# Slice attention on folded weights, with three layer norms moved into the stages that read them

**Profiler page.** One profiled execution on the slowest core, in us unless ns is written; L12 is line 12 of the kernel. 1 busy time (PEld: TensorE's weight loads), 2 busy tenths in 40 slices (PEclk: granted clock), 3 DMA queues, 4 the chain that ended last, 5 costly groups with the idle time before them and its releaser, 6 DMA issues. The chain is left out here.

```text
span 2476.4 us, 42874 instructions
## 1 busy us (share of the span) xinstructions
PE 1935.0 (78%) x12455; PEld 1707.3 (69%) x12456; DVE 1417.8 (57%) x4152; ACT 1094.2 (44%) x2065; POOL 1646.5 (66%) x1434
## 2 busy tenths in 40 slices
PE   2999999999999999994943999980566666661968
PEld 1888888888888888883942989870454544441867
DVE  5566767677776666663835111115655555547973
ACT  1555556565665655652410111110366666651321
POOL 1577888888888888887746777756777777750000
PEclk9999999999999999997955999995778788865988
DMA  7776666666666666665413352333333333370001
GB/s 199 196 174 147 126 136 127 129 141 137 133 141 131 141 137 133 144 132 105 118 43 101 110 154 92 113 105 87 90 106 105 104 104 105 105 81 24 1 10 42
DMA packets 164734, 279.22 MB, mean 113 GB/s; under 512 B 36623, under 2 KB 104444, under 8 KB 164161
## 3 DMA queue, kind: packets, MB, share of 16 engines
q0 software_dynamic: 92320, 142.07, 29.5%
q1 hardware_dynamic: 71441, 134.85, 18.9%
q10 hardware_dynamic: 900, 1.50, 0.3%
HBM read 266.13 MB, written 70.37 MB: 136 GB/s over the span
## 5 line engine op out<-in xcount | busy, mean ns | idle before, releaser
L714 POOL DMA_INDIRECT edge_sums<-edge_agg,edge_slot x316 | 550.6, 1742 | 116.0 <-issue 86.0
L700 POOL DMA_INDIRECT edge_nf<-node_table,edge_node_idx x316 | 330.2, 1045 | 153.0 <-issue 92.9
L1056 POOL DMA_INDIRECT slot_table<-by_src_pair,by_src_row_i x320 | 324.0, 1012 | 138.3 <-issue 91.1
L1894 POOL DMA_INDIRECT att_got<-head_table,att_idx x352 | 337.0, 957 | 112.2 <-issue 85.1
L508 PE MATMUL edge_e_ps<-edge_w_high,edge_hid_low 128*128 128x256 f32 x1264 | 368.4, 291 | 35.6 <-DVE edge_pre L913 20.6
L908 DVE TENSOR_TENSOR edge_hid_low<-edge_whole,edge_hid_high 128x512 fp32r<-128x512 f32 x316 | 216.5, 691 | 300.2 <-ACT edge_hid_high L848 299.7
L509 PE MATMUL edge_e_ps<-edge_w_low,edge_hid_high 128*128 128x256 f32 x1264 | 352.4, 279 | 0.0
L510 PE MATMUL edge_e_ps<-edge_w_high,edge_hid_high 128*128 128x256 f32 x1264 | 352.1, 279 | 0.0
L508 PEld LDWEIGHTS edge_e_ps<-edge_w_high,edge_hid_low 128*128 128x128 f32 x1264 | 239.8, 190 | 56.0 <-DVE edge_hid_low L908 29.9
L508 PE MATMUL edge_h_ps<-edge_eat_high,edge_w_low 128*128 128x512 f32 x632 | 252.2, 399 | 24.8 <-DVE edge_eat_low L904 24.0
L862 ACT ACTIVATE edge_agg<-edge_s_ps 128x1024 f32<-128x1024 f32 x79 | 81.1, 1026 | 392.6 <-PE edge_s_ps L788 389.1
(11 more groups left out here) (338 smaller groups left out, 3758.0 us busy)
## 6 DMA issues: line engine op xcount, KB each, us to landing
moe_w<-in_L_ffn_w_dram SPq DMA_DIRECT2D x162, 512.0 KB
edge_ea<-in_edge_attr_dram SPq DMA_DIRECT2D x77, 448.0 KB
edge_dst_row<-dst_rows SPq DMA_DIRECT2D x79, 256.0 KB, 4.7
routed<-moe_out SPq DMA_DIRECT2D x54, 128.0 KB
att_got<-head_table,att_idx POOLq DMA_INDIRECT x352
edge_sums<-edge_zeros SPq DMA_DIRECT2D x8, 640.0 KB
slot_table<-by_src_pair,by_src_row_i POOLq DMA_INDIRECT x320
edge_nf<-node_table,edge_node_idx POOLq DMA_INDIRECT x316
```

What stands on the lines that cost most here:

```text
L700: pool.indirect_dma_start(nf[u][:, j, :], None, m.node_table[:, :], bass.IndirectOffsetOnAxis(ap=node_idx[u][:, j:j + 1], axis=0)).then_in ...
L714: pool.indirect_dma_start(m.sums[k][:, :], bass.IndirectOffsetOnAxis(ap=slot[u][:, j:j + 1], axis=0), agg[u][:, j, :], None, compute_op=AL ...
L1056: pool.indirect_dma_start(m.slot_table[:, :], bass.IndirectOffsetOnAxis(ap=self.row_i[:, c:c + 1], axis=0), self.pair[:, c, :], None).then ...
L1894: pool.indirect_dma_start(got[v][:, j, :], None, m.head_table[:, :], bass.IndirectOffsetOnAxis(ap=idx[v][:, j:j + 1], axis=0)).then_inc(la ...
```

**Starting point.**

| what | us |
|---|---|
| time, median of 3 runs (2476.51 to 2483.12) | 2477.59 |
| the profiled execution's own time | 2478.1 |
| its span in the profile | 2476.4 |
| TensorE matmul busy | 1935.0 |
| VectorE busy | 1417.8 |
| ScalarE busy | 1094.2 |
| GpSimd busy | 1646.5 |
| last write of x by graph attention ends | 2255.2 |
| first tile of the slice loop on VectorE | 2290.8 |
| slice tokens copied out | 2393.7 |
| last add to x | 2473.7 |

**Reference program.**

```python
def _layernorm(x, axis=-1, eps=1e-05):
    m = jnp.mean(x, axis=axis, keepdims=True)
    v = jnp.var(x, axis=axis, keepdims=True)
    return (x - m) / jnp.sqrt(v + eps)
...
    fx_mid = (x @ W_fx + b_fx).reshape(B, N, H, D).transpose(0, 2, 1, 3)
    x_mid = (x @ W_x + b_x).reshape(B, N, H, D).transpose(0, 2, 1, 3)
    temp = jnp.clip(temperature, 0.1, 5.0)
    slice_weights = jax.nn.softmax((x_mid @ W_slice + b_slice) / temp, axis=-1)
    slice_norm = slice_weights.sum(axis=2)
    slice_token = jnp.einsum('bhnc,bhng->bhgc', fx_mid, slice_weights)
    slice_token = slice_token / (slice_norm[..., None] + 1e-05)
    q = slice_token @ W_q
    k = slice_token @ W_k
    v = slice_token @ W_v
    attn = jax.nn.softmax(jnp.einsum('bhgc,bhkc->bhgk', q, k) * SCALE, axis=-1)
    out_slice = jnp.einsum('bhgk,bhkc->bhgc', attn, v)
    out_x = jnp.einsum('bhgc,bhng->bhnc', out_slice, slice_weights)
    out_x = out_x.transpose(0, 2, 1, 3).reshape(B, N, INNER)
    return out_x @ W_out + b_out
...
x = x + _L0_gnn_ref(_layernorm(x, axis=-1), ...)
x = x + _L0_ffn_ref(_layernorm(x, axis=-1)[None], ...)[0]
x = x + _L1_gnn_ref(_layernorm(x, axis=-1), ..., edge_index, 2500)
x = x + _L1_ffn_ref(_layernorm(x, axis=-1)[None], ...)[0]
```

**Change tried.** Six weight products are formed ahead, in the block that combines the experts' outputs: W_x times the scaled W_slice, its bias row, W_q times W_k transposed, and W_v times W_out. The load and split of the slice stage's weights go there too. In the slice stage one product of the rows with the folded weight gives the logits, with the bias as a matmul of two rows; b_fx is added to the summed tokens, b_out by GpSimd. The products, rows and weights have two to four buffers, and the softmax of a tile is finished after the next has been begun. The attention between slices uses the folded weights, and 14 of the 20 transposes of the slice weights are put between its matmuls. Second, third and fourth layer norm become part of the blocks that read them, with a semaphore for each tile. The placing constants 7 and 18 become one of 25.

```diff
...
+class LayerNorm:
+    def normalise(self, dve):
+        for t in range(TILES):
+            last = dve.bn_aggr(self.mv[:, t, :], self.m.stats[:, t, :])
+        self.m.steps.link(last)
+        dve.tensor_scalar(self.var[:], self.mv[:, :, 1], LN_EPS, None, ALU.add).then_inc(self.m.var_ready, 1)
+        dve.wait_ge(self.m.std_ready, self.turn)
+        self.m.steps.link(dve.reciprocal(self.rstd[:], self.std[:]))
+        for t in range(TILES):
+            dve.tensor_scalar(self.y[:, t, :], self.x[:, t, :], self.mv[:, t, 0:1], self.rstd[:, t:t + 1],
+                              ALU.subtract, ALU.mult).then_inc(self.normed, 1)
...
+def turn_own_rows(nc, pe, m, n, t_ps, turned_in, turned, norm):
+    pe.wait_ge(norm.normed, (n + 1) * ST)
...
+                norm.normalise(dve)
...
+class SliceWeights:
...
+    def multiply(self, pe, ident):
+        pe.wait_ge(self.landed, self.LOADS)
+        for p in range(PAIRS):
+            for k in range(KD):
+                pe.transpose(self.t_ps[:, p, k * P:(k + 1) * P], self.wx[:, k, p * P:(p + 1) * P], ident[:])
+        for n in range(3):
+            last = pe.transpose(self.s_ps[:, n, :], self.qkv[:, n, :], ident[:])
+        last.then_inc(self.turned, 1)
+        pe.wait_ge(self.turned_in, 2)
+        pe.wait_ge(self.scaled_ready, 1)
+        for k in range(KD):
+            for p in range(PAIRS):
+                pe.matmul(self.xs_ps[:, k, p * P:(p + 1) * P], self.wx_t[:, p, k * P:(k + 1) * P], self.scaled[:, p, :], start=True, stop=True)
+        for p in range(PAIRS):
+            last = pe.matmul(self.b_ps[0:1, p * P:(p + 1) * P], self.bx[:, p:p + 1], self.scaled[:, p, :], start=True, stop=True)
+        last.then_inc(self.products_up, 1)
+        pe.matmul(self.s_ps[:, 3, :], self.qkv_t[:, 0, :], self.qkv_t[:, 1, :], start=True, stop=True)
+        for p in range(PAIRS):
+            last = pe.matmul(self.vo_ps[:, p, :], self.qkv_t[:, 2, :], self.wo[:, p, :], start=True, stop=True)
+        last.then_inc(self.products_up, 1)
+    def copy(self, act):
+        act.wait_ge(self.turned, 1)
+        act.activation(self.wx_t[:], self.t_ps[:], ACT.Copy).then_inc(self.turned_in, 1)
+        act.activation(self.qkv_t[:], self.s_ps[:, 0:3, :], ACT.Copy).then_inc(self.turned_in, 1)
+        act.activation(self.f_high[:], self.wf[:], ACT.Copy).then_inc(self.high_ready, 1)
+        act.wait_ge(self.products_up, 1)
+        act.activation(self.xs_high[:], self.xs_ps[:], ACT.Copy).then_inc(self.high_ready, 1)
+        act.wait_ge(self.products_up, 2)
+        act.activation(self.qk[:], self.s_ps[:, 3, :], ACT.Copy, scale=SA_D ** -0.5)
+        act.activation(self.vo[:], self.vo_ps[:], ACT.Copy)
...
+    def split(self, dve, chain):
+        dve.wait_ge(self.scaled_ready, 1)
+        dve.wait_ge(self.products_up, 1)
+        chain.link(dve.tensor_tensor(self.bias[:], self.bias[:], self.b_ps[0:1, :], ALU.add))
+        chain.link(dve.tensor_copy(self.bias_rows[0:1, :], self.bias[:]))
+        dve.tensor_tensor(self.bias_low[:], self.bias[:], self.bias_rows[0:1, :].bitcast(F32), ALU.subtract).then_inc(self.low_ready, 1)
+        dve.wait_ge(self.high_ready, 1)
+        dve.tensor_tensor(self.f_low[:], self.wf[:], self.f_high[:].bitcast(F32), ALU.subtract)
+        dve.wait_ge(self.high_ready, 2)
+        dve.tensor_tensor(self.xs_low[:], self.xs_ps[:], self.xs_high[:].bitcast(F32), ALU.subtract)
...
+                slices.zero(dve)
                 for n, (k, t) in enumerate(items):
+                    if n == len(items) // 2:
+                        slices.scale(dve, m.steps)
+                    if n == len(items) * 3 // 4:
+                        slices.split(dve, m.steps)
...
+                def logits(tile):
+                    u, nodes = tile // ST % 2, slice(tile % ST * LANES, (tile % ST + 1) * LANES)
+                    pe.wait_ge(low_ready, tile // ST + 1)
+                    if tile >= 2:
+                        pe.wait_ge(shifted, tile - 1)
                     for k in range(KD):
+                        split_product(nc.tensor, lg_ps[tile % 2][0:LANES, :], (zth[u][:, k, nodes], ztl[u][:, k, nodes]),
+                                      (sw.xs_high[:, k, :], sw.xs_low[:, k, :]), start=k == 0, stop=False)
+                    nc.tensor.matmul(lg_ps[tile % 2][0:LANES, :], sw.one_rows[:], sw.bias_rows[:], start=False, stop=True).then_inc(logits_up, 1)
+                def features(tile):
+                    u, nodes = tile // ST % 2, slice(tile % ST * LANES, (tile % ST + 1) * LANES)
+                    if tile >= 2:
+                        pe.wait_ge(fx_ready, tile - 1)
+                    for k in range(KD):
+                        last = split_product(nc.tensor, fx_ps[tile % 2][0:LANES, :], (zth[u][:, k, nodes], ztl[u][:, k, nodes]),
+                                             (sw.f_high[:, k, :], sw.f_low[:, k, :]), start=k == 0, stop=k == KD - 1)
                     last.then_inc(fx_up, 1)
+                def sum_tokens(tile):
                     pe.wait_ge(fx_ready, tile + 1)
                     pe.wait_ge(w_ready, tile + 1)
                     for p in range(PAIRS):
+                        last = nc.tensor.matmul(tokens_of(p), s.weights[:, tile, p * P:(p + 1) * P], fx[tile % FX][:, p, :],
+                                                start=False, stop=tile == TILES - 1 and p % 2 == 1)
                     last.then_inc(summed, 1)
...
+                turn_rows(0)
+                zero_tokens()
+                for tile in range(TILES):
+                    if tile % ST == 0 and tile // ST + 1 < STEPS:
+                        turn_rows(tile // ST + 1)
+                    logits(tile)
+                    features(tile)
+                    if tile >= 2:
+                        sum_tokens(tile - 2)
+                sum_tokens(TILES - 2)
+                sum_tokens(TILES - 1)
...
+                    nc.vector.tensor_tensor(ztl[n % 2][:], t_ps[n % 2][:, :, 0:SW], zth[n % 2][:].bitcast(F32), ALU.subtract).then_inc(low_ready, 1)
+                def shift(tile):
                     dve.wait_ge(logits_up, tile + 1)
+                    if tile >= 1:
+                        dve.wait_ge(shifted, tile)
+                    nc.vector.tensor_reduce(big[:], by_head(lg_ps[tile % 2][0:LANES, :]), AX_X, ALU.max).then_inc(chain_s, 1)
+                    dve.wait_ge(chain_s, begun_steps(tile) + 1)
+                    if tile >= 2:
                         dve.wait_ge(w_ready, tile - 1)
+                    nc.vector.tensor_tensor(by_head(lg[tile % 2][:]), by_head(lg_ps[tile % 2][0:LANES, :]),
+                                            big[:].unsqueeze(2).to_broadcast(heads), ALU.subtract).then_inc(shifted, 1)
+                def normalise(tile):
                     dve.wait_ge(exp_ready, tile + 1)
+                    if tile >= 1:
                         dve.wait_ge(w_ready, tile)
+                    at = begun_steps(min(tile + 1, TILES - 1)) + 1
+                    nc.vector.tensor_reduce(total[:], by_head(lg[tile % 2][:]), AX_X, ALU.add).then_inc(chain_s, 1)
+                    dve.wait_ge(chain_s, at + 1)
                     nc.vector.reciprocal(total[:], total[:]).then_inc(chain_s, 1)
+                    dve.wait_ge(chain_s, at + 2)
+                    nc.vector.tensor_tensor(by_head(s.weights[:, tile, :]), by_head(lg[tile % 2][:]),
+                                            total[:].unsqueeze(2).to_broadcast(heads), ALU.mult).then_inc(w_ready, 1)
...
+class WeightTurns:
...
+    def turn(self, pe, tile):
+        if tile >= 2:
+            pe.wait_ge(self.kept, tile - 1)
+        for p in range(PAIRS):
+            last = pe.transpose(self.t_ps[tile % 2][:, p, 0:LANES], self.s.weights[:, tile, p * P:(p + 1) * P], self.m.ident[0:LANES, 0:LANES])
+        last.then_inc(self.up, 1)
+    def keep(self, act, tile):
+        act.wait_ge(self.up, tile + 1)
+        act.activation(self.turned[:, tile, :, :], self.t_ps[tile % 2][:, :, 0:LANES], ACT.Copy).then_inc(self.kept, 1)
+TURNED_EARLY = (3, 2, 2, 5, 2)
...
+                turn_some(0)
                 pe.wait_ge(tok_ready, 1)
+                turn_pairs(ps[0], tok)
+                turn_some(1)
                 pe.wait_ge(taken, 1)
+                pairwise(ps[1], lambda p: sw.qk[:], lambda p: tok_t[:, p, :])
+                pairwise(wide_ps, lambda p: tok_t[:, p, :], lambda p: sw.vo[:, p, :])
+                pe.wait_ge(taken, 2)
+                pairwise(ps[2], lambda p: q_t[:, p, :], lambda p: tok_t[:, p, :])
+                turn_some(2)
+                turn_some(3)
+                pe.wait_ge(exp_ready, 1)
+                turn_pairs(ps[0], at)
+                turn_some(4)
                 pe.wait_ge(taken, 3)
+                pe.wait_ge(v_ready, 1)
+                pairwise(wide_ps, lambda p: at_t[:, p, :], lambda p: v[:, p, :])
...
+                for t in range(TILES):
+                    if early + t < TILES:
+                        turns.turn(pe, early + t)
```

(151 more changed lines are left out.)

405 lines of the change are left out of this document (177 added, 228 removed).

**Predicted.** VectorE was taken to bound the slice loop, then TensorE after the change. Savings of 21 + 16 + 11 + 10 + 8 - 2 = 64 us, less 4 for fill and drain, gave 2418 us, range 2402 to 2436.

**Effect.** Faster: a run takes 2.6% less time than it did.

The changed kernel takes 2415.39 us (median; 2411.93 to 2416.96) against 2477.56 for the one before, a ratio of 0.9744 with a 95% interval of 0.9729 to 0.976: 62 us faster. The profiled execution's span goes from 2476.4 to 2414.9 us.

| stretch | before, us | after, us | saved |
|---|---|---|---|
| start to the second norm's first aggregate | 1254.2 | 1250.2 | 3.9 |
| second norm and gate logits | 35.2 | 27.9 | 7.2 |
| from there to the third norm (experts, combine) | 431.0 | 433.5 | -2.5 |
| third norm to the end of graph attention | 535.5 | 532.5 | 3.1 |
| fourth norm's statistics to the first logits | 36.3 | 18.9 | 17.4 |

What follows compares the result with a forecast made beforehand.

Steps and rivals of the forecast that it cites:

- Ahead of the loop: Fourth norm's end to first step, 19.6 us: all but some 3 move into the expert combine; 16 saved, perhaps 2 given back.
- Second and third norm: Second norm, overlapped with gate steps that keep VectorE waiting, gives 6 us; third about 2, since GpSimd's placings end little sooner.
- Token stage: No 9.4 us TensorE wait for W_out, fewer products and copies, small cost for inserted transposes: 11 of 31 us saved.
- Last stage: Loses its 5.5 us bias add and most transposes; at 1.73 us a tile, about 38 us instead of 48.
- Slice loop: VectorE's pace of 5.05 us a tile gives way to TensorE's; twenty tiles take 80 us instead of 101, 21 saved.
- 4.0 us a tile: TensorE's time in the slice loop: 13 products at an estimated 0.22 us in sequence, plus token sums and transposes.
- fill and drain: Pipeline fill and drain: 4 us taken off the summed saving of 64 us.
- The slower side: TensorE-bound slice loop at half clock, 8 us a tile, about 2498 us; slower by over 0.3% had chance 0.02.

**Why the prediction was right, and where it was not.**

The main cause of the 62 us: work of the slice block that stood in line moved to where engines had time, and the rest of the gain is shorter stages. The largest piece is the stretch ahead of the slice loop, 17.4 us, and there the place of the preparation of the slice weights decides. With the loads and weight products put back ahead of the slice stage, as a block of their own, the kernel took 2436.86 us, 1.05% of the old time or 26 us above the changed kernel (ratios to the kernel before 0.9849 and 0.9744); the block itself was 24.4 us long. Hidden beside the gathers of the combine it costs 2.5 us there, by the stretch from the gate logits to the third norm (431.0 to 433.5 us; over all profiles 429.7 to 431.0 without the preparation and 431.6 to 434.7 with it). The folding, the weight products formed ahead, pays because it is hidden: in line it made the way from graph attention to the first logits 45.0 us long, against 36.9 in the kernel before and 19.4 in the changed one, and the loop that it serves got only 8.5 us shorter. In the loop the folding, the moved biases and the added buffers act together; no run separates them.

- **Ahead of the loop, forecast 16 us less and 2 given back.** Right in size: 17.4 and 2.5. The forecast took the stretch for loads, splits and first products, all but 3 us of which would move. By the trace 10.2 us of it were the wait for the loads and the splits; the other 7 go with the first transposes, which now run beneath the fourth norm, and with a shorter chain to the first logits. No run prices these apart.
- **Second and third norm, forecast 6 and 2.** Right, a little low: 7.2 and 3.1 by the traces, and 9.5 us when they alone were changed (2464.01 against 2473.49). The third gives less because GpSimd's 25 placings fill that stage, 0.96 to 0.99 us each at first and up to 2.09 while VectorE works on the head rows: counted from the norm's first aggregate, VectorE began on the head rows after 11.2 us instead of 16.6, but the first gather behind that stage came only 2.8 us sooner.
- **Token stage, forecast 11.** Right, a little low: 13.1 of 31.3. The forecast put 9.4 of it down to the wait for W_out, but the tokens were ready only 5.6 us before W_out landed. TensorE's first transposes of the tokens come 6.1 us sooner after the slice tokens (2.5 us instead of 8.6), and the chain behind them, with two products and some copies fewer, is 7.0 us shorter. This is read from the two traces; no run puts the load back alone.
- **Last stage, forecast 10.** Right: 10.5, from 2.16 to 1.73 us for a tile without transposes, and no bias pass ahead. One step of the reasoning was incomplete: the early transposes are worth more as a head start than as work moved. With no tile transposed ahead of the last stage the kernel lost 28 us, since each tile then waits for its own transposes and copy (3.1 us a tile); with one tile transposed ahead, the last stage was 7.1 us longer.
- **Slice loop, forecast 21.** The mechanism was right, TensorE took over from VectorE; the size was not: 8.5. The term at fault is that of 4.0 us a tile, which measured 4.5, 10 us over 20 tiles. Its 13 products had been priced alike at 0.22 us. Twelve took 0.23; the thirteenth, the bias of two rows, cost 0.62 and so 0.4 of the 0.5 us: without it a step of two tiles took 7.8 us instead of 9.0, and with its rows padded by zeros to 128 it took 8.2. The rest of the miss is the loop before: reckoned as twenty times 5.05 us, 101, it took 98.7 between the marks that give 90.2 after. The clock at its start cost little: TensorE, busy 3.7 of the 15 us ahead of the loop, ran its products 0.43 us apart, at 1.2 GHz, the lower of its two levels, from 2262 to 2267 us (granted clock 0.50), and the first four tiles took 18.6 us where four later ones take 18.0.
- **What made up for it.** 4 us had been taken off for fill and drain, the other stages brought about 6 us more than forecast, and the changed kernel's trace enters the second norm 3.9 us earlier, in code that the change doesn't touch. In the six profiles with the changed slice stages that entry lay between 1246.5 and 1250.3 us, in the two without, the kernel before and the one with the two norms alone, at 1254.2 and 1252.3. That points to the changed program rather than to chance, but no run shows how. The forecast of 2418 was thus right partly because errors cancelled.

The slower side, a loop at half the clock, did not come: the granted clock was 0.50 for the loop's first 4 us and 1.00 from 2282 us to its end.

The Trainium skill (TensorE: Matmul & The Clock Gate, section "LDWEIGHTS (loading the stationary operand)") says that a weight load takes its time by columns, whatever the rows. The trace agrees for the load itself: 0.18 us with 2 rows and with 128. The sequence differs all the same, as the bias matmul of two rows shows. The same page, section "Back-to-back issue gap", gives 131 ns as the sustained spacing of 512-column matmuls and about 216 ns by its formula for an isolated one. Here such products, each with a weight load of its own, came 0.23 us apart at a granted clock of 1.00, so the measurement decides, and it lies near the larger.

**What to carry to other kernels.**

When a stage begins with loads, splits or products of constants, look for an earlier stage whose engines wait for something else: that was worth more here than the work saved in the loop. When one engine's load falls, price the next engine in sequence, by the distance between starts, and not all of its instructions alike; a small matmul of another shape can cost more than a full one (0.62 us against 0.23 here). Moving work early also gives a head start: take that away alone before you price the move.

**What was not expected of the hardware.**

- A matmul with a stationary operand of 2 rows among ones of 128 breaks the overlap of weight load and product on both sides: starts 0.33 and 0.43 us apart and once more 0.33, against 0.23. With the same operand padded to 128 rows the load began with the product before it, and all starts were 0.23 us apart. A change of row count alone is not enough: the token sums with 125 rows follow a product of 128 rows after 0.24 us, their load running beside it. Where between 2 and 125 rows the overlap is lost, and whether the rows that the operand lies on matter, was not tried.
- The token stage took 18.2 us with 14 tiles' transposes between its products and 18.3 with none: the granted clock was 0.91 in the first and 0.71 in the second, and the four wide products from the folded weights ran 1.89 us in the first and 3.01 us in the second.
